# Attention: low shares in pairs, a reciprocal kept in PSUM, and maxima over two PSUM banks

## What was changed

The low shares of two neighbouring chunks are made by one GpSimd instruction; the two chunks of an item that VectorE did go to GpSimd. `prob` and `p_lo` become 8 slots of a pair, whose chunks lie one behind the other without a gap. LAG goes from 8 to 10. The reciprocal of the row sums is written to PSUM behind the context and read there by the division, and TensorE waits for the division before it uses a context bank again. The first pass of a row of over 512 keys puts its two chunks into two neighbouring banks (an empty place in the ring keeps them aligned) and one reduction takes the maximum over both. The copy, the subtraction and the minimum that wrote the shift become three short reductions.

```diff
@@ -479,15 +479,16 @@
     NC = len(second)
     FG0 = HI * GT
     assert NC == len(first) == 48 and NG == 2
-    LAG, RP, SB, FB = 8, 16, 2, 4
-    LO_ON_DVE = tuple(FG0 + 2 * GT * h + GT - 1 for h in (0, 2))
+    LAG, RP, SB, FB = 10, 16, 2, 4
     SHIFT1_AT, SHIFT0_AT = 3, FG0 + 3
     SPLIT_AT = (4, 8, 12, 16, 20)
 
-    def lo_count(n):
-        i, c = n // NC, n % NC
-        on_dve = sum(1 for j in LO_ON_DVE if j <= c)
-        return i * len(LO_ON_DVE) + on_dve if c in LO_ON_DVE else i * (NC - len(LO_ON_DVE)) + c + 1 - on_dve
+    def width(n):
+        return G - P * second[n % NC][3]
+
+    def place_in_pair(n):
+        start = width(n - 1) if n % 2 else 0
+        return n // 2 % (RP // 2), slice(start, start + width(n))
 
     def last_chunk(m):
         i, g, h = m // 8, m // 4 % 2, m % 4
@@ -495,17 +496,23 @@
 
     finish_at = {last_chunk(m) + LAG + 1: m for m in range(8 * ITEMS)}
 
-    FIRST, SHIFT = 0, 1
+    FIRST, SHIFT, EMPTY = 0, 1, 2
     ring = []
+
+    def enter_first(f):
+        if first[f % NC][0] == 1 and first[f % NC][3] == 0 and len(ring) % 2 == 1:
+            ring.append((EMPTY, len(ring)))
+        ring.append((FIRST, f))
+
     for c in range(NC):
-        ring.append((FIRST, c))
+        enter_first(c)
         if c == FG0 + 1:
             ring.append((SHIFT, 0))
     ring.append((SHIFT, 1))
     for i in range(ITEMS):
         for c in range(NC):
             if i < ITEMS - 1:
-                ring.append((FIRST, NC * (i + 1) + c))
+                enter_first(NC * (i + 1) + c)
             if c == SHIFT1_AT and i >= 1:
                 ring.append((SHIFT, NG * i + 1))
             if c == SHIFT0_AT and i < ITEMS - 1:
@@ -523,14 +530,12 @@
         qT = s.sb("qT", [P, 2, HI, T], F32R)
         kT = s.sb("kT", [P, 2, HI, T], F32R)
         v3 = s.sb("v3", [P, 2, TT, HI, VW], BF16)
-        pmax = s.sb("pmax", [P, HI, GT, 2])
-        negmax = s.sb("negmax", [P, HI, TT])
+        negmax = s.sb("negmax", [P, HI, TT, 2])
         shiftc = s.sb("shiftc", [P, TT, P], F32R)
         stage = s.sb("stage", [2 * HI, NG, G], F32R)
-        prob = s.sb("prob", [P, RP, G])
-        p_lo = s.sb("p_lo", [P, RP, G], F16)
+        prob = s.sb("prob", [P, RP // 2, 2 * G])
+        p_lo = s.sb("p_lo", [P, RP // 2, 2 * G], F16)
         parts = s.sb("parts", [P, 2, GT, D])
-        recip = s.sb("recip", [P, 2, GT])
         ctx_sb = s.sb("ctx_sb", [P, 2, TT, W])
         ps_first = s.ps("ps_first", [P, FB, G])
         ps_second = s.ps("ps_second", [P, SB, G])
@@ -541,11 +546,11 @@
         qk_loaded = s.sems("qk_loaded", HI)
         v_loaded = s.sems("v_loaded", 2)
         first_done, first_read = s.sem("first_done"), s.sem("first_read")
-        negmax_made, shift_hi_made, shift_written = s.sem("negmax_made"), s.sem("shift_hi_made"), s.sem("shift_written")
+        shift_hi_made, hi_negated, shift_written = s.sem("shift_hi_made"), s.sem("hi_negated"), s.sem("shift_written")
         shift_in_psum, stage_ready = s.sem("shift_in_psum"), s.sem("stage_ready")
         shift_spread = s.sems("shift_spread", NG)
         second_done, exp_ready = s.sem("second_done"), s.sem("exp_ready")
-        lo_by_dve, lo_by_pool = s.sem("lo_by_dve"), s.sem("lo_by_pool")
+        lo_ready = s.sem("lo_ready")
         pv_done = s.sem("pv_done")
         parts_ready, recip_ready, ctx_ready = s.sem("parts_ready"), s.sem("recip_ready"), s.sem("ctx_ready")
         ctx_stored = s.sems("ctx_stored", 2 * NG)
@@ -638,12 +643,10 @@
 
         @block.gpsimd
         def _(pool):
-            for n in range(NC * ITEMS):
-                if n % NC in LO_ON_DVE:
-                    continue
-                r, w = n % RP, G - P * second[n % NC][3]
-                pool.wait_ge(exp_ready, n + 1)
-                nc.gpsimd.tensor_tensor(p_lo[:, r, :w], prob[:, r, :w], high_half(r)[:, :w], ALU.subtract).then_inc(lo_by_pool, 1)
+            for n in range(0, NC * ITEMS, 2):
+                r, w = n // 2 % (RP // 2), width(n) + width(n + 1)
+                pool.wait_ge(exp_ready, n + 2)
+                nc.gpsimd.tensor_tensor(p_lo[:, r, :w], prob[:, r, :w], high_half(r)[:, :w], ALU.subtract).then_inc(lo_ready, 1)
 
         @block.scalar
         def _(act):
@@ -664,11 +667,11 @@
             for i in range(ITEMS):
                 for c in range(NC):
                     n = NC * i + c
-                    w = G - P * second[c][3]
+                    r, cols = place_in_pair(n)
                     act.wait_ge(second_done, n + 1)
-                    if n >= RP:
-                        act.wait_ge(pv_done, n + 1 - RP)
-                    nc.scalar.activation(prob[:, n % RP, :w], ps_second[:, n % SB, :w], ACT.Exp, scale=SCALE).then_inc(exp_ready, 1)
+                    if n >= RP and n % 2 == 0:
+                        act.wait_ge(pv_done, n + 2 - RP)
+                    nc.scalar.activation(prob[:, r, cols], ps_second[:, n % SB, :width(n)], ACT.Exp, scale=SCALE).then_inc(exp_ready, 1)
                     if c == SHIFT1_AT and i >= 1:
                         take_shift(i, 1)
                     if c == SHIFT0_AT and i < ITEMS - 1:
@@ -684,42 +687,39 @@
             dve.wait_ge(zeroed, 1)
 
             def reduce(i, c):
+
                 g, h, t, part, k0, w = first[c]
                 f = NC * i + c
+                if part < g:
+                    return
                 dve.wait_ge(first_done, f + 1)
-                out = negmax[:, h, t:t + 1] if g == 0 else pmax[:, h, t - GT, part:part + 1]
-                nc.vector.tensor_reduce(out, ps_first[:, slot(FIRST, f), :w], AX_X, ALU.max, negate=True).then_inc(first_read, 1)
+                bank = slot(FIRST, f - part)
+                nc.vector.tensor_reduce(negmax[:, h, t, 0:1], ps_first[:, bank:bank + part + 1].rearrange("p b g -> p (b g)")[:, :G * part + w],
+                                        AX_X, ALU.max, negate=True).then_inc(first_read, part + 1)
 
             def write_shift(i, g):
                 tiles = slice(GT * g, GT * (g + 1))
-                if g == 0:
-                    dve.wait_ge(first_read, NC * i + FG0)
-                else:
-                    dve.wait_ge(first_read, NC * i + NC)
-                    nc.vector.tensor_reduce(negmax[:, :, tiles], pmax[:], AX_X, ALU.min).then_inc(negmax_made, 1)
-                    dve.wait_ge(negmax_made, i + 1)
+                dve.wait_ge(first_read, NC * i + (FG0, NC)[g])
                 if i >= 1:
                     dve.wait_ge(shift_in_psum, NG * (i - 1) + g + 1)
-                src = negmax[:, :, tiles].rearrange("p h t -> p t h")
-                nc.vector.tensor_copy(shiftc[:, tiles, 0:2 * HI:2], src).then_inc(shift_hi_made, 1)
+                pair = negmax[:, :, tiles].rearrange("p h t k -> p t h k")
+                hi, lo = shiftc[:, tiles, 0:2 * HI:2], shiftc[:, tiles, 1:2 * HI:2]
+                nc.vector.tensor_reduce(hi, pair[:, :, :, 0:1], AX_X, ALU.max).then_inc(shift_hi_made, 1)
                 dve.wait_ge(shift_hi_made, NG * i + g + 1)
-                nc.vector.tensor_tensor(shiftc[:, tiles, 1:2 * HI:2], src, shiftc[:, tiles, 0:2 * HI:2].bitcast(F32),
-                                        ALU.subtract).then_inc(shift_written, 1)
-
-            def lo_part(n):
-                r = n % RP
-                dve.wait_ge(exp_ready, n + 1)
-                nc.vector.tensor_tensor(p_lo[:, r], prob[:, r], high_half(r), ALU.subtract).then_inc(lo_by_dve, 1)
+                nc.vector.tensor_reduce(pair[:, :, :, 1], hi.bitcast(F32).unsqueeze(3), AX_X, ALU.max, negate=True).then_inc(hi_negated, 1)
+                dve.wait_ge(hi_negated, NG * i + g + 1)
+                with nc.allow_low_precision(reason="the remainder is an operand of fp32r matmuls"):
+                    nc.vector.tensor_reduce(lo, pair, AX_X, ALU.add).then_inc(shift_written, 1)
 
             def add_parts(m):
                 acc = ps_ctx[:, m % 2, 0:GT * VW].rearrange("p (t w) -> p t w", w=VW)
-                dve.wait_ge(pv_done, last_chunk(m) + 1)
                 nc.vector.tensor_reduce(parts[:, m % 2], acc[:, :, 1:VW].rearrange("p t (a d) -> p t d a", d=D), AX_X,
                                         ALU.add).then_inc(parts_ready, 1)
 
             def invert(m):
                 acc = ps_ctx[:, m % 2, 0:GT * VW].rearrange("p (t w) -> p t w", w=VW)
-                nc.vector.reciprocal(recip[:, m % 2], acc[:, :, 0]).then_inc(recip_ready, 1)
+                dve.wait_ge(pv_done, last_chunk(m) + 1)
+                nc.vector.reciprocal(ps_ctx[:, m % 2, GT * VW:GT * VW + GT], acc[:, :, 0]).then_inc(recip_ready, 1)
 
             def divide(m):
                 i, g, h = m // 8, m // 4 % 2, m % 4
@@ -728,7 +728,7 @@
                 if h == 0 and i >= 2:
                     dve.wait_ge(ctx_stored[NG * (i % 2) + g], 16 * (i // 2))
                 nc.vector.tensor_tensor(ctx_sb[:, i % 2, GT * g:GT * (g + 1), h * D:(h + 1) * D], parts[:, m % 2],
```

(22 more changed lines are left out.)

## The computation

```python
q = _rope((x @ w_q.T).reshape(Bc, Tc, H, D).transpose(0, 2, 1, 3))   # Bc, Tc, H, D = 4, 1024, 16, 32
k = _rope((x @ w_k.T).reshape(Bc, Tc, H, D).transpose(0, 2, 1, 3))
v = (x @ w_v.T).reshape(Bc, Tc, H, D).transpose(0, 2, 1, 3)
scores = jnp.einsum('bhqd,bhkd->bhqk', q, k) * SCALE
scores = jnp.where(tok_mask[None, None], scores, -jnp.inf)           # causal by blocks of 64
attn = jax.nn.softmax(scores, axis=-1)
ctx = jnp.einsum('bhqk,bhkd->bhqd', attn, v)
```

## The kernel as it stood

| | us |
|---|---|
| time, median of 3 runs (lowest to highest) | 2204.95 (2202.38 to 2205.81) |
| the profiled execution: its time, its span | 2201.51, 2199.7 |
| TensorE busy in the span (share) | 2052.7 (93%) |
| VectorE busy | 1590.2 (72%) |
| ScalarE busy | 1140.7 (52%) |
| GpSimd busy | 978.7 (44%) |
| 300 to 1050 us, attention with its edges (750 us): TensorE, VectorE, ScalarE, GpSimd busy | 674.46, 640.50, 449.51, 664.32 |
| granted TensorE clock in that stretch | 0.95 |

### Its profile

How to read it: one execution, slowest core, us unless ns; L and a number is a source line. 1 busy time by engine, 2 the same in 40 slices (tenths; PEclk the granted TensorE clock), 3 DMA queues, 4 the chain that set the end, 5 groups by cost and what they waited for, 6 DMA issues and landing times. The chain is left out here.

```text
span 2199.7 us, 41399 instructions
## 1 busy us (share of the span) xinstructions
PE 2052.7 (93%) x14952; PEld 1714.9 (78%) x14952; DVE 1590.2 (72%) x3465; ACT 1140.7 (52%) x2301; POOL 978.7 (44%) x1451
## 2 busy tenths in 40 slices
PE   6999976999999999979996999999999999999997
PEld 5777754776767676658885988898899998898896
DVE  6676746999999999837884666666666666666665
ACT  4434331666666666646665444444444544444443
POOL 3555432999999999978771000000000000000001
PEclk9999995999999999989997999999999999999998
DMA  6555457544454444238876011111111111111101
GB/s 210 183 179 186 149 184 171 132 118 131 118 129 120 124 126 120 79 91 296 310 281 215 2 58 55 57 58 58 49 58 58 38 35 58 54 58 58 52 22 34
DMA packets 145404, 248.26 MB, mean 113 GB/s; under 512 B 18224, under 2 KB 70512, under 8 KB 145072
## 3 DMA queue, kind: packets, MB, share of 16 engines
q1 hardware_dynamic: 135984, 220.45, 34.3%
q10 hardware_dynamic: 9216, 25.17, 2.9%
HBM read 146.31 MB, written 96.63 MB: 110 GB/s over the span
## 5 line engine op out<-in xcount | busy, mean ns | idle before, releaser
L646 POOL TENSOR_TENSOR b_p_lo<-b_prob 128x512 f16<-128x512 f32 (+3 forms) x736 | 594.2, 845 | 52.5 <-ACT b_prob L671 52.5
L671 ACT ACTIVATE b_prob<-b_ps_second 128x512 f32<-128x512 f32 (+3 forms) x768 | 376.6, 491 | 180.9 <-PE b_ps_second L788 154.1
L1522 ACT ACTIVATE k_raw<-e_ps_h,k_b_sb 128x256 f32<-128x256 f32 x512 | 241.0, 471 | 418.7 <-PE e_ps_h L1651 418.6
L1639 PEld LDWEIGHTS e_ps_h<-k_w,f_w 128*128 128x128 f32 x3072 | 398.2, 188 | 28.1 <-issue 4.8
L1639 PE MATMUL e_ps_h<-k_w,f_w 128*128 128x256 f32 x3072 | 404.3, 280 | 4.9 <-PEq L34 4.4
L1672 PE MATMUL e_ps_y<-f_w,e_h_hi 128*128 128x512 f32 x1024 | 363.4, 395 | 0.0
L788 PE MATMUL b_ps_second<-b_qT,b_kT 128*128 128x512 f32 (+3 forms) x768 | 326.4, 425 | 6.6 <-DMA b_qT<-b_stage 6.4
L1572 DVE TENSOR_TENSOR k_raw<-k_raw,k_x_in 128x256 f32<-128x256 f32 x256 | 107.7, 421 | 303.2 <-ACT k_raw L1522 303.2
L95 POOL TENSOR_TENSOR e_coef<-e_mean_var,k_norm_consts 128x1 f32<-128x1 f32 x32 | 8.8, 274 | 704.3 <-DVE e_mean_var L1609 704.3
L1531 ACT ACTIVATE e_h_hi<-k_raw 128x256 fp32r<-128x256 f32 (+1 forms) x512 | 266.6, 521 | 84.4 <-DVE k_raw L1574 84.4
L802 PEld LDWEIGHTS b_ps_ctx<-b_v,b_prob 128*128 128x128 bf16 x2304 | 183.1, 98 | 157.5 <-POOL b_p_lo L646 64.4
(11 more groups left out here) (155 smaller groups left out, 3566.9 us busy)
## 6 DMA issues: line engine op xcount, KB each, us to landing
qk_cols<-a_qk_sb SPq DMA_DIRECT2D x128, 256.0 KB
b_qT<-qk_cols SPq DMA_DIRECT2D x192, 128.0 KB, 3.2
b_kT<-qk_cols SPq DMA_DIRECT2D x192, 128.0 KB, 3.5
xnT_tiles<-c_xnT ACTq DMA_DIRECT2D x32, 512.0 KB, 4.6
k_w<-xnT_tiles SPq DMA_DIRECT2D x16, 1024.0 KB, 5.2
v_rows<-a_v_sb SPq DMA_DIRECT2D x32, 388.0 KB, 6.1
b_v<-v_rows SPq DMA_DIRECT2D x16, 776.0 KB, 4.7
a_x_sb<-x SPq DMA_DIRECT2D x16, 512.0 KB, 5.6
```

The costliest lines, as they stand in the source:

```text
L646: nc.gpsimd.tensor_tensor(p_lo[:, r, :w], prob[:, r, :w], high_half(r)[:, :w], ALU.subtract).then_inc(lo_by_pool, 1)
L671: nc.scalar.activation(prob[:, n % RP, :w], ps_second[:, n % SB, :w], ACT.Exp, scale=SCALE).then_inc(exp_ready, 1)
L1522: nc.scalar.activation(h[:, f % 2, k], ps_h[:, bank(t, f), 0:G], ACT.Gelu_apprx_tanh, bias=b1_sb[:, f:f + 1]).then_inc((h0_ready, h1_ready ...
L1639: nc.tensor.matmul(ps_h[:, b, 0:G], wts.w1[:, w_, c, cols], xT[:, u, :, x_, c], start=first, stop=False, skip_group_check=True)
```

## A guess before measuring

The prediction took GpSimd to bound the attention stage. About 33 us less GpSimd work, the middle of 21 and 48 us, plus about 2 us for fewer reductions at the start gave 2170 us, range 2140 to 2192 us.

## Timing with the edit

About level: a run takes 0.43% less time than it did.

| | before | with the change |
|---|---|---|
| time, median (lowest to highest) | 2204.95 us (2202.38 to 2205.98, 5 runs) | 2194.3 us (2189.36 to 2199.78, 5 runs) |
| span of the profiled execution | 2199.7 us (its time 2201.51 us) | 2187.2 us (its time 2189.36 us) |

The ratio is 0.9957, 95% interval 0.9937 to 0.9977: faster, by 10.65 us between the medians (9.5 us by the ratio), where 35 us were forecast; 2194.3 us lies above the range of 2140 to 2192 us.

A forecast was written before the change was run, and what follows sets the result against it.

The forecast's parts named there:

- What bounds attention: Attention stage: GpSimd sets the pace, busy 594.2 us after its start, so the stage's time is the sum of its instructions.
- The sum of GpSimd's instructions: Low shares in attention: 384 pairs take 518.4 us for columns and 54.6 us for instructions, 573 us, 21 us less.
- The optimistic bound of 546 us: GpSimd's low shares in attention without any loss to VectorE: 518.4 us for columns plus 384 x 0.073, 48 us less.
- GpSimd held by VectorE: Attention: VectorE and GpSimd exclude each other while both work in SBUF, which costs GpSimd an estimated 51 us.
- The start of the stage: Attention, before GpSimd's first chunk: fewer reductions ahead of it save about 2 us.
- The way to the other side: Attention: two-bank maximum frees banks late, padded ring stalls TensorE, 256 x 0.25 us, 64 us, about 2234 us; slower 0.08.

## Review

### Why the gain was a third of the forecast

**What bounds attention: right before, wrong after.** The prediction took GpSimd as the pace of the stage, since it was busy without a gap from its first chunk to its last, and put the new time as the sum of its new instructions. The step that failed is that sum taken as the time: it held GpSimd busy throughout in the new kernel as well, without asking what feeds it once it is faster. With the change GpSimd runs dry once an item, 1.5 to 2.1 us each time, 25 us in all.

**The main cause of the measured time.** Making the low shares in pairs took 43.4 us from GpSimd's work (594.2 to 550.8 us), and the later product with v (LAG 10 for 8) gave most of the rest back: the load of the next v waits for that product, the transfers of the shift (the negated row maxima, put under q for the second pass) stand behind the load in the same queue, TensorE stalls on them once an item (its weight loads for 18.3 us in all, 6.9 before), and GpSimd gets no chunk. With the two requests exchanged and nothing else the kernel took 2173.1 us, with LAG 8 and nothing else 2172.2 us, against 2194.3 us. Each edit alone gets 20 to 22 us back (ratios to the old kernel of 0.9866 and 0.9859 instead of 0.9957). Without this stall the forecast of 2170 us would have been met within about 3 us, in part by luck: GpSimd's work shrank by 10 us more than the 33 us forecast, while 6.6 us of gaps remained and its first chunk came later instead of earlier.

**LAG was in the diff and in no term.** The prediction does not name it. LAG is how many chunks the product with v runs behind the second pass, so it also sets the moment at which v may be overwritten, and this was not followed into the queue. In the old kernel LAG 10 alone costs 7.6 us: a slower GpSimd still has chunks to work on while TensorE's weight loads stall for 19.8 us. The wait was there before, hidden by the slower engine.

**The sum of GpSimd's instructions: the size near, the parts not.** Forecast were 546 to 573 us, with 561 us as the middle (33 us less; the exact middle of the two is 34.5 less), and 550.8 were measured. The price of 1.76 ns a column was read from mean durations, and the means, that of the 512-wide shares above all, also hold the times in which VectorE kept GpSimd waiting. By medians the old kernel's shares of 512, 384, 256 and 128 columns took 1037, 828, 611 and 396 ns, the new kernel's pairs of 1024, 896 and 384 columns 1893, 1680 and 827 ns: 1.67 ns a column in both, and with it about 145 ns an instruction in both. So the 352 instructions saved were worth 51 us, the 32 shares moved from VectorE cost 27 us (16,384 columns), and the remaining 19 to 21 us are such waits that are gone. The optimistic bound of 546 us came close by luck: it took 73 ns an instruction, half of what was measured, and 26 us too much for the columns.

**GpSimd held by VectorE: the mechanism right, the size too large.** The prediction put the loss at 51 us: 0.6 us for each of 32 shares, 0.2 us for each of 128 divisions and 0.1 us for each of 64 short steps. In the old kernel's trace GpSimd's instructions that took over 20 ns longer than the median of their width add up to 22.9 us: 14.0 us beside VectorE's shares (0.44 us each), 6.4 us beside its divisions (0.05 us each), 0.5 us beside the short steps, 2.1 us beside weights that VectorE splits in this stage. Only the last remain in the new kernel, 2.0 us. So 21 us could be lost to the change and not 51. A second measurement agrees: with the division back on two SBUF operands GpSimd's work grew by 5.4 us, 42 ns a division, a fifth of the forecast.

The waiting is mostly on VectorE's side: with both operands in SBUF its division took 273 to 1975 ns, and 274 to 289 ns with one operand in PSUM. The Trainium skill, SBUF — State Buffer, section "SBUF: two separate sides", says that VectorE with two SBUF inputs and GpSimd reading SBUF exclude each other for a whole instruction, and that the one that starts first has it. This trace agrees: 95 of the 128 divisions on two SBUF operands took over 350 ns, and every one of these ended 146 to 153 ns after a GpSimd instruction had ended. In the old kernel the same holds for 110 of 128 (145 to 152 ns).

**The start of the stage.** Fewer reductions ahead of the first chunk were to give 2 us; GpSimd's first wait grew by 2.3 us instead, 0.4 us of it because the first pair waits for two exponentials; why the first exponential itself came 1.9 us later stays open.

**The way to the other side.** 256 stalls at banks freed late did not come: TensorE waited for the maxima 43 times at its weight loads, as often as before, for 19.2 instead of 12.7 us, and for 18.4 us in the kernel that had the shift's transfers ahead of the v load and was 30 us faster than before.

### What to carry to other kernels

When the engine that sets the pace gets faster, the next question is what feeds it: list every wait ahead of its producers that its backlog has hidden so far, and price each as if it were bare. A pipeline lag is also the moment at which a buffer comes free, and so the moment of the next load; in a queue that issues in order, whatever stands behind that load moves with it. Put the request that is needed first ahead of the one that waits for a late release.

### What the runs showed that was not expected

- Where one operand of a small VectorE operation lies was worth as much as the whole change as measured: with the reciprocal in SBUF the division took 727 ns instead of 278, and the kernel 2204.6 us instead of 2194.3. Only 5.4 us are GpSimd's own work. The rest reaches it as gaps, and of the 13.9 us of gaps that came on top, 8.4 us follow waits of TensorE for a maximum: a longer division makes the maximum behind it on VectorE late.
- A stall need not go to zero: with LAG 8 TensorE's weight loads still waited 11.0 us for the shift, against 18.3 with LAG 10, and the kernel was as fast as with no such wait at all (2172.2 and 2173.1 us).
